# A convolution block and a mixture of experts: early maxima, x turned by the DMA, and 24 unread products

## The diff under test

Four things change. The maxima are taken over all 8 experts, in 19 units (8 of W1, b1, 8 of W2, 2 of b2), loaded into three stages in a buffer of the convolution and reduced by VectorE in steps 2 to 8 of the last batch; one product with ones sums them, and one set of scales serves all batches. A chunk of x is split before it is turned (two calls each on ScalarE and VectorE), and one DMA transpose turns the halves; TensorE's transposes and products for the bounds are gone. TensorE does 24 products into a PSUM buffer that nobody reads, once the first chunk is turned. And some loads, splits and waits at the start of the second part are reordered.

```diff
+UNITS_1, UNITS = EXPERTS + 1, 2 * EXPERTS + 1 + B2_UNITS
+STAGES, UNITS_SLOT = 3, {2: 2, 3: 3, 4: 3, 5: 3, 6: 4, 7: 2, 8: 2}
...
+            sp.wait_ge(v_turned, V_TURNS * IMGS)
+            for u in range(UNITS):
+                if u >= STAGES:
+                    sp.wait_ge(unit_taken, u - STAGES + 1)
+                src, dst = unit(u)
+                sp.dma_start(dst, src).then_inc(unit_loaded[u % STAGES], 16)
             for n in range(XB):
                 load_back(n)
...
+            def take_unit(u):
+                dve.wait_ge(unit_loaded[u % STAGES], 16 * (u // STAGES + 1))
+                nc.vector.tensor_reduce(largest[:, u:u + 1], unit(u)[1] if u == EXPERTS else stage[u % STAGES],
+                                        AX.XY if u == EXPERTS else AX.X, ALU.max, apply_absolute_value=True).then_inc(unit_taken, 1)
...
+                        first = sum(UNITS_SLOT[s] for s in UNITS_SLOT if s < k)
+                        for u in range(first, first + UNITS_SLOT.get(k, 0)) if b == B - 1 else ():
+                            take_unit(u)
...
+                if n == IMGS - 2:
+                    pe.wait_ge(unit_taken, UNITS)
+                    nc.tensor.matmul(pC[:, SUMS_AT:SUMS_AT + UNITS], ones[:, :], largest[:, :],
+                                     start=True, stop=True).then_inc(units_summed, 1)
...
+XSLOTS, XAHEAD = 4, 3
+WARM = 24
...
-        xh = sb("xh", [P, 2, CC, CN], F16)
-        xl = sb("xl", [P, 2, CC, CN], F16)
+        xs2 = sb("xs2", [P, 2, 2, CC, CT, P], F16)
+        xT = sb("xT", [P, XSLOTS, 2, CC, CN], F16)
...
+            def turn_x(b, m):
+                n, s = CHUNKS * b + m, m % 2
+                sp.wait_ge(xl_ready, n + 1)
+                after(sp, h_ready, JB * (n - XSLOTS + 1))
+                sp.dma_start_transpose(xT[:, n % XSLOTS].rearrange("p a c (t x) -> p (a c t) x", x=P),
+                                       xs2[:, s].rearrange("p a c t x -> p (a c t x)")).then_inc(x_turned[s], 16)
...
             for m in range(2):
                 load_chunk(0, m)
+            sp.dma_start(bet[:, :], beta.broadcast_to([P, C])).then_inc(gb_loaded, 16)
+            sp.dma_start(gam[:, :], gamma.broadcast_to([P, C])).then_inc(gb_loaded, 16)
             sp.wait_ge(r_step, 16)
             load_experts(0)
-            sp.dma_start(bet[:, :], beta.broadcast_to([P, C])).then_inc(gb_loaded, 16)
-            sp.dma_start(gam[:, :], gamma.broadcast_to([P, C])).then_inc(gb_loaded, 16)
             for m in range(2, AHEAD):
                 load_chunk(0, m)
+            for m in range(XAHEAD):
+                turn_x(0, m)
...
             def take_x(b, m):
-                act.wait_ge(x_turned, 2 * (n + 1))
-                if not (is_first(b) and m < 2):
-                    act.wait_ge(h_ready, JB * (n - 1))
-                nc.scalar.activation(xh[:, s], pT[:, :, 0:CN], ACT.Copy, scale=X_SCALE).then_inc(xh_ready, 1)
+                if n >= 2:
+                    act.wait_ge(x_turned[s], 16 * (n // 2))
+                act.wait_ge(tn_made, 2 * (n + 1))
+                for c in range(CC):
+                    last = nc.scalar.activation(xs2[:, s, 0, c], tnk[:, m % NBUFS, :, c * P:(c + 1) * P], ACT.Copy, scale=X_SCALE)
+                last.then_inc(xh_ready, 1)
...
 # VectorE, start of the second part
             half = JB // 2
-            take_x(0, 0)
-            largest_w1(0)
-            scales_1(0)
+            take_x(0, 1)
             split_w1(0)
             split_hidden(0, 0, range(JB))
-            take_x(0, 1)
-            largest_w2(0)
-            scales_2(0)
-            split_w2(0)
+            take_x(0, 2)
+            split_w2(0, high=True)
             split_b2(0)
...
 # TensorE, start of the second part
-            turn_x(0, 0)
-            pe.wait_ge(xl_ready, 1)
-            bound(0, 0)
+            pe.wait_ge(x_turned[0], 16)
+            for _ in range(WARM):
+                nc.tensor.matmul(pH[:, HBUFS - 1, 0:CN], xT[:, 0, 0, 0, 0:P], xT[:, 0, 0, 0, :], start=True, stop=True)
             layer1(0, 0)
-            turn_x(0, 1)
-            bound(0, 1)
+            pe.wait_ge(r_step, R_STEPS + 1)

             def body(b):
                 for m in range(CHUNKS):
                     if later(b, m, 1, CHUNKS):
                         layer1(*later(b, m, 1, CHUNKS))
-                    if later(b, m, 2, CHUNKS):
-                        turn_x(*later(b, m, 2, CHUNKS))
                     layer2(b, m)
```

More of the change, by code:

```diff
@@ L76 @@
 SIG_STEPS = 7
+EXPERTS = 8
+B2_UNITS = 2
+UNITS_1, UNITS = EXPERTS + 1, 2 * EXPERTS + 1 + B2_UNITS
+STAGES, UNITS_SLOT = 3, {2: 2, 3: 3, 4: 3, 5: 3, 6: 4, 7: 2, 8: 2}
+SUMS_AT = 448
 class Steps:
@@ L248, in mix_phase @@
         xs = xs_all[0:TT, :].rearrange("p (s t a c) -> p s t a c", s=2, t=NT, a=2)
+        stage = [xs_all[:, k * 4 * C * 2:(k + 1) * 4 * C * 2].bitcast(F32) for k in range(STAGES)]
         spare = sb("spare", [1, 1], F32)
@@ L407, in mix_phase @@
         mean_step = sem("mean_step")
+        unit_loaded = [sem(f"unit_loaded{s}") for s in range(STAGES)]
+        unit_taken = sem("unit_taken")
+        units_summed = sem("units_summed")
+        wsum_taken = sem("wsum_taken")
         stats_turned = sem("stats_turned")
@@ L524, in third, with unit @@
             return range(k * NT // 3, (k + 1) * NT // 3)
+        def unit(u):
+            ew1, eb1, ew2, eb2 = experts
+            here = stage[u % STAGES]
+            if u in (EXPERTS, UNITS_1 + EXPERTS, UNITS_1 + EXPERTS + 1):
+                if u == EXPERTS:
+                    return eb1.rearrange("e p f -> p e f"), here[:, 0:EXPERTS * 4].rearrange("p (e f) -> p e f", e=EXPERTS)
+                part, h = EXPERTS // B2_UNITS, u - UNITS_1 - EXPERTS
+                return eb2.rearrange("(h e) c -> h (e c)", e=part)[h:h + 1].broadcast_to([P, part * C]), here[:, 0:part * C]
+            e, w = (u, ew1) if u < EXPERTS else (u - UNITS_1, ew2)
+            return w[e].rearrange("(f p) c -> p f c", p=P), here.rearrange("p (f c) -> p f c", f=w.shape[1] // P)
         def load_w(eng, g):
@@ L1193, in _ @@
                                     AX.X, ALU.add).then_inc(mean_step, 1)
+            dve.wait_ge(units_summed, 1)
+            nc.vector.tensor_copy(wsum[:, :], pC[:, SUMS_AT:SUMS_AT + UNITS]).then_inc(wsum_taken, 1)
             dve.wait_ge(mean_step, 3)
@@ L1199, in _ @@
             dve.wait_ge(mean_step, 5)
+            dve.wait_ge(wsum_taken, 1)
         @block.tensor
@@ L1461, in _ @@
             sum_shifts(B - 1)
-EXPERTS, TOPK, FH = 8, 2, 512
+TOPK, FH = 2, 512
 FB = FH // P
@@ L1548, in ffn_phase @@
         w1_loaded = [sem(f"w1_loaded{k}") for k in range(TOPK)]
-        b_loaded = sem("b_loaded")
+        b1_loaded = sem("b1_loaded")
+        b2_loaded = sem("b2_loaded")
         w2_loaded = sem("w2_loaded")
@@ L1557, in ffn_phase @@
         tn_made = sem("tn_made")
-        x_turned = sem("x_turned")
+        x_turned = [sem(f"x_turned{s}") for s in range(2)]
         xh_ready = sem("xh_ready")
@@ L1573, in ffn_phase, with scale_of @@
         out_stored = [sem(f"out_stored{s}") for s in range(2)]
[L1575 to L1581, removed]
+        def scale_of(what, n=1):
+            return sc[:, what:what + n]
         block = ctx.enter_context(nc.Block())
@@ L1619, in load_experts @@
                                  ).then_inc(w2_loaded, 16)
+                for k, e in enumerate(chosen):
+                    sp.dma_start(b2r[:, k], eb2[ds(e, 1), :].broadcast_to([P, C])).then_inc(b2_loaded, 16)
             def ew_b(eb1, e):
@@ L1640, in body @@
                         load_experts(b + 1)
+                    if later(b, m, XAHEAD, CHUNKS):
+                        turn_x(*later(b, m, XAHEAD, CHUNKS))
                     store_chunk(b, m)
@@ L1678, in _ @@
         def _(act):
[L1679 to L1685, removed]
             def split_w1(b):
@@ L1692, in split_w1 @@
                     act.wait_ge(w1_loaded[k], 16 * (b + 1))
-                    if k == 0:
-                        act.wait_ge(sc_step, SC_STEPS * b + SC1_STEPS)
-                    nc.scalar.activation(w1h[:, k], w1r[:, k], ACT.Copy, scale=scale_of(b, W1_UP)).then_inc(w1hi_ready, 1)
+                    if is_first(b) and k == 0:
+                        act.wait_ge(sc_step, SC_STEPS)
+                    nc.scalar.activation(w1h[:, k], w1r[:, k], ACT.Copy, scale=scale_of(W1_UP)).then_inc(w1hi_ready, 1)
             def split_w2(b):
                 act.wait_ge(w2_loaded, 32 * (b + 1))
-                act.wait_ge(sc_step, SC_STEPS * (b + 1))
-                if not is_first(b):
-                    act.wait_ge(y_ready, CT * CHUNKS * b)
+                act.wait_ge(sc_step, SC_STEPS + 1)
+                act.wait_ge(y_ready, CT * CHUNKS * b)
                 for k in range(TOPK):
@@ L1743, in normalise @@
                 last.then_inc(tn_made, 2)
+            for k in range(2):
+                act.wait_ge(r_step, (2, 11)[k])
```

(168 more changed lines are left out.)

69 lines of the change are left out of this document (24 added, 45 removed).

## The program it belongs to

```python
x = x + conv_ref(ln_c(x), ...)            # 49 softmax weights per pixel, dilation 2
t = to_tokens(x)                          # (4, 2304, 256)
# ffn_ref on u = ln_t(t), for each batch b:
logits = mean(u, axis=1) @ Wr + br        # (4, 8)
top_w, top_i = top_k(softmax(softmax(logits) * scale), 2)
h = gelu(einsum('nd,edf->enf', u, W1) + b1)      # D = 256, F = 512
y = einsum('enf,efd->end', h, W2) + b2
out = layer_norm(sum_e w[e] * y[e] + u, gamma, beta)
t = t + out
```

## Where the time went without the edit

| | |
|---|---|
| median of 3 runs | 1035.77 us (1035.22 to 1038.62) |
| profiled execution, its own time | 1034.37 us |
| its span | 1032.5 us |
| mean granted clock of TensorE | 0.971 |
| TensorE busy | 946.6 us (92%) |
| VectorE busy | 739.1 us (72%) |
| ScalarE busy | 540.9 us (52%) |
| GpSimd busy | 148.0 us (14%) |
| DMA | 77.05 MB, 75 GB/s over the span |

### Its profile

How to read it: one execution, slowest core, us unless ns; L and a number is a source line. 1 busy time by engine, 2 the same in 40 slices (tenths; PEclk the granted TensorE clock), 3 DMA queues, 4 the chain that set the end, 5 groups by cost and what they waited for, 6 DMA issues and landing times. The chain is left out here.

```text
span 1032.5 us, 19234 instructions
## 1 busy us (share of the span) xinstructions
PE 946.6 (92%) x7533; PEld 726.6 (70%) x7533; DVE 739.1 (72%) x1850; ACT 540.9 (52%) x963; POOL 148.0 (14%) x163
## 2 busy tenths in 40 slices
PE   2777999999999999999999546999999999999997
PEld 1676666776677667668999524777877777777776
DVE  4876466378648735466698756699979987998766
ACT  5685334435344422234374247667675867586751
POOL 1100100000000020201132220111211121121111
PEclk9999999999999999999898858999999999999999
DMA  9631111013202101014475350421242124211101
GB/s 242 178 92 47 47 46 47 24 37 94 74 1 63 49 25 42 25 47 104 113 222 150 100 163 1 121 66 32 62 123 62 32 62 130 57 46 49 47 16 46
DMA packets 89690, 77.05 MB, mean 75 GB/s; under 512 B 24604, under 2 KB 86445, under 8 KB 89502
## 3 DMA queue, kind: packets, MB, share of 16 engines
q1 hardware_dynamic: 89600, 75.83, 26.5%
HBM read 46.42 MB, written 29.40 MB: 73 GB/s over the span
## 5 line engine op out<-in xcount | busy, mean ns | idle before, releaser
L1240 PE MATMUL pM<-V,U 128*128 128x368 f16 (+3 forms) x2016 | 319.4, 314 | 0.0
L1240 PEld LDWEIGHTS pM<-V,U 128*128 128x128 f16 x2016 | 194.3, 97 | 100.6
L1728 ACT ACTIVATE gf<-pH,b1c,sc 128x384 f32<-128x384 f32 x192 | 128.0, 669 | 110.3 <-issue 89.8
L1922 DVE SCALAR_TENSOR_TENSOR gl<-gf,sc,gh 128x384 f16<-128x384 f32 x192 | 146.1, 792 | 43.5 <-ACT gh L1719 43.0
L2079 PE MATMUL pY<-w2h,gh 128*128 128x256 f16 x576 | 157.0, 273 | 0.0
L2079 PE MATMUL pY<-w2h,gl 128*128 128x256 f16 x576 | 157.0, 273 | 0.0
L2079 PE MATMUL pY<-w2l,gh 128*128 128x256 f16 x576 | 157.0, 273 | 0.0
L2063 PE MATMUL pH<-xh,w1h 128*128 128x384 f16 x384 | 127.0, 331 | 5.7 <-DVE w1l L1881 4.1
L716 ACT CAST V<-pV 128x384 f16<-128x384 f32 x96 | 45.5, 477 | 155.3 <-PE pV L1211 155.2
L2063 PE MATMUL pH<-xl,w1h 128*128 128x384 f16 x384 | 126.8, 330 | 0.0
L2063 PE MATMUL pH<-xh,w1l 128*128 128x384 f16 x384 | 126.8, 330 | 0.0
(11 more groups left out here) (259 smaller groups left out, 1457.3 us busy)
## 6 DMA issues: line engine op xcount, KB each, us to landing
xa<-in_xt SPq DMA_DIRECT2D x16, 576.0 KB, 6.3
xs_scratch<-xs SPq DMA_DIRECT2D x16, 576.0 KB, 4.4
tk<-t_scratch SPq DMA_DIRECT2D x24, 384.0 KB, 3.5
out<-o SPq DMA_DIRECT2D x24, 384.0 KB, 2.7
U<-xs_scratch SPq DMA_DIRECT2D x16, 480.0 KB, 4.5
w1r<-in_ew SPq DMA_DIRECT2D x8, 512.0 KB, 4.3
w2r<-in_ew SPq DMA_DIRECT2D x8, 512.0 KB, 6.1
V<-in_w1g SPq DMA_DIRECT2D x5, 784.0 KB, 16.2
```

The source lines that it names most:

```text
L1240: return nc.tensor.matmul(out[:, :, first:end], U[:, k, hi_u, piece, :], V[:, b % 2, hi_v, k, c, :, first + TILES * d:end + TILES * d], st ...
L1728: nc.scalar.activation(gf[:, (JB * m + j) % GBUFS, :], pH[:, (JB * m + j) % HBUFS, 0:CN], ACT.Gelu, bias=b1c[:, j // FB, j % FB:j % FB + 1 ...
L1922: stt(gl[:, sl, j, :], gf[:, (JB * m + j) % GBUFS, :], scale_of(b, G_UP), gh[:, sl, j, :], ALU.mult, ALU.subtract).then_inc(g_step, 1)
```

## A guess before measuring

The prediction took TensorE to set the pace from about 640 us to the end. From 1035.8 us it took 15.8 (transposes), 2 (bounds) and 2 (start), added 2 (maxima): 1018 us, 8 times in 10 between 1007 and 1028.

## Timing with the edit

The edit saved 1.5% of the run time.

| | before | after |
|---|---|---|
| median | 1035.49 us (1033.15 to 1038.62, 4 runs) | 1020.07 us (1017.82 to 1022.30, 4 runs) |
| ratio, 95% interval | | 0.9849 [0.9814, 0.9884] |
| span of the profiled execution | 1032.5 us | 1019.1 us |
| TensorE busy | 946.6 us | 930.4 us (91%) |
| VectorE busy | 739.1 us | 734.0 us (72%) |

A forecast was written before the change was run, and what follows sets the result against it.

The forecast's parts named there:

- the transposes: Chunks of the second part: dropping six fp32 transposes gives back about 0.66 us a chunk, 15.8 us over 24 chunks.
- the small products of the bounds: Second part, TensorE: the sixteen tiny products for the bounds go, a gain of about 2 us.
- VectorE stays below 90%: Chunks: VectorE, 86.5% busy before, stays below 90% and keeps up at 16.0 us a chunk.
- a DMA transpose of 384 KB ends well within 16 us: Chunks: condition for TensorE to stay the bound; three chunks of lead hide the transpose's latency.
- the way to a slower kernel that it named: Chunks: DMA transposes over 17 us each; at 18 us a chunk, about 1068 us. Chance of slower 0.08.
- the first turned chunk lands at 611 us: Start of the second part: SyncE issues the first turn near 607.96 us; it lands perhaps at 611.
- the unread products hold layer 1 until 618 us: Start of the second part: 24 unread products, partly at low clock, hold layer 1 until about 618, against 609.5 before.
- The start: Start of the second part: waits of 4.1 us for w1l and 6.8 us for maxima shrink; gain 2 us, not 10.
- the maxima in the convolution: Convolution: the moved maxima take 21 us of VectorE in some 40 us; charged as a 2 us loss.
- buffers and its idle time afterwards hide most: Convolution: VectorE, up to 7.61 us of 10 busy before, lags for a while; most is hidden, 2 us charged.
- The sum, 1018 us: Whole kernel: 1035.8 - 15.8 - 2 - 2 + 2 = 1018 us; faster by over 0.3% with chance 0.89.

## Review

### Why the prediction was right, and which of its terms was not

The main cause is TensorE's time in the chunks of the second part. Each chunk of 384 tokens contained six fp32 transposes, 0.66 us of 16.64 us, in a stretch where TensorE was 99.6% busy; after the change a chunk takes 15.99 us. With 22 sets of unread transposes put back, the changed kernel took 1034.49 us instead of 1020.07 us, a ratio of 1.0024 [0.9996, 1.0053] to the kernel before: the gain was gone. 21 of these sets lay in the chunks, which took 13.8 us more, 0.66 us a set.

Point by point:

- **The forecast took 15.8 us for the transposes and 2 us for the small products of the bounds.** From the first to the last product with the bias of layer 2 the chunks became 16.8 us shorter (382.7 to 365.9). Of this 13.8 us are the 21 sets of transposes in that stretch, at the 0.66 us forecast. The other 3.0 us are the bounds of three batches, which held TensorE for 3.1 us there: their products, and 1.2 us of waits for the maxima. Right, but the bounds held TensorE longer there than the 2 us forecast for all sixteen products.
- **It held that VectorE stays below 90% and that a DMA transpose of 384 KB ends well within 16 us.** VectorE was busy 82.70 us of the 100 from 700 us on, and a transpose landed 3.6 us after its issue (median of 24). Right; the way to a slower kernel that it named, transposes of over 17 us, was far off.
- **It said that at the start the first turned chunk lands at 611 us and the unread products hold layer 1 until 618 us, in the times of the kernel before.** The mean over the tokens, the cut ahead of the experts, stands 6.1 us later in the trace of the changed kernel; with that taken off, the products began at 611.4 us and layer 1 at 618.1 us. The start won 2.9 us where 2 were forecast. Right. With the unread products left out the start was 2.8 us shorter still (45.0 us against 47.8). The weights were split at 612.9 us and x was turned at 617.5 us, so these products only stood ahead of layer 1. The clock rose from 0.50 to full at about 624 us with them and without them; without them it was layer 1 that ran meanwhile.
- **It charged 2 us for the maxima in the convolution, as "buffers and its idle time afterwards hide most".** This term failed: the last batch of the convolution lost 7.0 us (168.2 to 175.2). The 21 us of work were right. But VectorE already had 22.3 us of work of its own from 400 to 440 us in the kernel before, and 22.3 + 21 don't fit in 40; it was 97.6% busy from 410 to 420 us afterwards, against 76%. In its order the reductions stood ahead of the low halves of the spread weights, so TensorE waited 5.4 us in one place, where it had waited 0.7 us, and its granted clock, 1.00 before that wait, was 0.71 from 440 to 450 us: the 21 products behind the wait took 4.94 us instead of 3.33. TensorE had no idle time up to there that could have taken it up: before, it was 100% busy to 430 us. With the reductions cut to 64 of 1024 columns and all loads kept, the stage took 168.1 us again and the kernel 1015.75 us, so the 9 MB of loads cost nothing by themselves. In the changed kernel 1.71 us of the wait were VectorE waiting for a load; the loads share three buffers that only a reduction frees, so late reductions also make late loads. That buffers and idle time would hide most was argued from one row of 10 us and not from the sum.
- **The sum, 1018 us, against 1020.07 us measured.** The three stages that the change touches sum to -16.8 - 2.9 + 7.0 = -12.7 us, against -17.8 in the forecast. Chunks and start together were forecast at -19.8 us and gave -19.7; the 5.1 us between the two sums are, but for 0.1 us, the term of the maxima in the convolution, 7.0 us for 2. The medians say -15.4 us, and the interval of the ratio is -12.0 to -19.3 us. That they came nearer to the forecast than the stages is luck as far as the runs show: stretches that do the same work differ by up to 3.7 us from execution to execution, so the medians can't be split finer than that.

What the forecast did not see is how the two main parts depend on each other. With the DMA turn as the only change the kernel took 1025.78 us, a ratio of 0.9927 [0.99, 0.9955] where the full change has 0.9849: about half of the gain, and 8.2 of the 12.7 us by the stages. TensorE then reached the bounds of each later batch before VectorE had the maxima, and waited 5.2 us where it had waited 1.2 us; the bounds and these waits held it for 7.5 us in all. The early maxima cost 7.1 us in the convolution, but beside that kernel they and what came with them won 7.5 us in the chunks and 4.1 us at the start. That is 4.5 us net, even with the unread products, which cost 2.8 us. That these maxima win only because they are early, and not by their single set of scales, was not tried.

### What to carry to other kernels

Where one engine sets the pace without a wait, work taken from it comes back in full, chunk by chunk (here 0.66 us for each six transposes); but look at once for the engine that was just ahead of it, since the quicker one runs into it. Work moved to another engine isn't free: add it to what that engine already does in the same stretch (here 22.3 + 21 us in 40), count what stands behind it in program order, and who waits for that. Two ways out stand open here and were not tried: idle stretches, or a place behind what TensorE needs. The first isn't free for the asking: VectorE had 8 us of 10 idle at 370 us, but the weights' three buffers lie in one that the convolution read until 377 us, and their first load started at 388 us. Products that only raise the clock delay the real work when they stand behind the same wait; whether they would have paid during the 12.8 us wait ahead of it was not tried.

### What the runs showed of the hardware

A DMA transpose from SBUF to SBUF of 128 x 1536 fp16 (393 KB, twelve tiles of 128 x 128) landed 3.6 us after its issue (median of 24, up to 8.6 us), and SyncE spent 1.44 us on issuing one (median; up to 5.2 us). The Trainium skill, page "VectorE: DVE Perf Modes", section "The three transpose paths", gives 1309 ns for one 128 x 128 bf16 tile by the DMA; an estimate of twelve in a row from it is 15.7 us. The measurement decides: twelve in one instruction took 3.6 us. The Trainium skill, the same page, section "Rules for kernel authors", says that a `tensor_reduce` on a hot path runs at the slowest rate of VectorE. This case agrees: a reduction took 1.209 us for 1024 fp32 columns and 0.209 us for 64, so 1.04 ns a column, and a `tensor_scalar` over 1024 fp32 columns took 0.75 us.

The same code of the first part took 112.3 us or 115.6 us in its last stage, with TensorE busy from 480 to 500 us in either and its granted clock at 1.00 or 0.83 there. Such a drop came there in two of six executions, both of kernels without the whole reductions in the convolution; of the three with them none had it, but one without them hadn't either. The other four dropped only from 500 us on, to 0.83 for 10 us or to about 0.9 for 20 us.
